# Second graph layer through a table of node messages, with slot masks for both gathers and GpSimd out of the loops

## What was changed

A tile of 125 sorted edges names at most seven neighbouring nodes here. The new kernel writes, once, how far an edge's node lies above the lowest of its tile, as seven mask rows in DRAM for layer 0. A gather is then a matmul with 7 rows in contraction, whose right side is a shifted window of the node table at an offset that TensorE's sequencer reads from SBUF, one per tile. For layer 1 it computes a table between the layers: the product of every node with the kernel for each of the 16 edge features (and the bias), in two float16 parts, 34 rows of 16 numbers per node, with one spare place in nine. The matmul of a tile contracts the edge's features (three rows of 16), nine mask rows and two rows of the bias with the window, and gives eight places of 16 numbers; the wrong places have a large number added, and three minimum operations in turn leave the right one. The edge features now have two float16 parts, with one scale for all edges that is found ahead of layer 0. Per block, 10 one-hots are kept in place of 7, ScalarE makes 8 in layer 1 in place of 15, VectorE 7 in place of 3; in layer 0 VectorE makes 16 in place of 14 and GpSimd none in place of 2. GpSimd only makes the nine masks of layer 1, some set-up tiles, and the spare places.

```diff
+    GROUP_AT = [0, 2, 4]
+    GROUP_TILES = [range(0, 8), range(8, 16), range(16, 25)]
...
+    SL = 7
+    W = 112
+    SHIFT7 = 9363
+    POS = S // LO * 9
+    WP = W // 8 * 9 + 9
+    ZP = SL + 1
...
-    ACT_TILES = [[1, 2, 1, 2, 1, 1, 1], [2, 2, 2, 3, 2, 2, 2]]
-    KEPT = [0, 1]
-    POOL_SUMS = [6]
-    DVE_SUMS = [k for k in range(NK) if k not in POOL_SUMS]
-    POOL_ONE_HOTS = [5, 6]
+    ACT_TILES = [[1, 2, 1, 2, 1, 1, 1], [1, 1, 2, 1, 1, 1, 1]]
+    KEPT = [1, 2, 1, 2, 1, 2, 1]
...
+            shifted = bass.AP(xtab_d.tensor, 0, [[2 * C, SL], [2 * C, NTX - SL + 1], [1, 2 * C]])
...
+            def load_slots(b, n, i):
+                z = L[0]
+                sp.wait_ge(z.gathered, slot_free(n))
+                sp.sem_inc(s_sp_waits, 1)
+                row = sp.value_load(offs[0][0:1, bass.ds(b * (T + 1) + T, 1)], min_val=0, max_val=NP * S)
+                sp.dma_start(mk[:, i, 0:BE], mask_d[0][:, bass.ds(b * BE, BE)]).then_inc(z.mask_in[i], 16)
+                sp.dma_start(xwin[:, i, 0:W * 2 * C].rearrange("p (w c) -> p w c", w=W), shifted[:, bass.ds(row, W), :]
+                             ).then_inc(z.win_in[i], 16)
...
+            def load_edges(b, n, i):
+                z = L[1]
+                sp.wait_ge(z.p_ready, n * NG + NG)
+                sp.sem_inc(s_sp_waits, 1)
+                for g, part in enumerate((0, 0, 1)):
+                    sp.dma_start(est[g * C:(g + 1) * C, i, 0:BE],
+                                 ef_d[part, :].rearrange("(c e) -> c e", c=C)[:, bass.ds(b * BE, BE)]
+                                 ).then_inc(z.edge_in[i], 16)
+            def load_masks(b, n, i):
+                z = L[1]
+                sp.dma_start(est[3 * C:3 * C + 9, i, 0:BE], mask_d[1][:, bass.ds(b * BE, BE)]).then_inc(z.mask_in[i], 16)
...
+                row = sp.value_load(offs[1][0:1, bass.ds(b * (T + 1) + T, 1)], min_val=0, max_val=NP * POS)
+                for at, rows in ((0, (0, 2 * C)), (2 * C, (0, C)), (3 * C + 9, (2 * C, 2 * C + 2))):
+                    sp.dma_start(ywin[at:at + rows[1] - rows[0], i, 0:WP, :], ytab_d[rows[0]:rows[1], bass.ds(row, WP), :]
+                                 ).then_inc(z.win_in[i], 16)
...
-            def halves(q, k, c):
-                z, m = L[1], CHUNKS[k]
-                pool.wait_ge(z.prod_ready, chunk_done(q))
-                pool.wait_ge(z.quart_ready, banks_free(q))
-                pool.sem_inc(s_pool_waits, 1)
-                nc.gpsimd.tensor_tensor(half[:, c, 0:m, :, :], prod[:, k, 0:m, :, 0:C // 2],
-                                        prod[:, k, 0:m, :, C // 2:C], ALU.add).then_inc(z.half_ready, 1)
...
-            def quarters(n, q, k, c):
...
-            def eighths(n, q, k):
...
-            def lows(q, k, c):
...
+                for s in range(9):
+                    if s == SL:
+                        pool.wait_ge(z.mask_out, r * 144 + 16 * SL)
+                        pool.sem_inc(s_pool_waits, 1)
+                    nc.gpsimd.tensor_scalar(mbuf[:, s % SL, 0:ME], mwork[:, 1, 0:ME], (32.0 + s if s < 8 else 32.0), MV,
+                                            (ALU.is_equal if s < 8 else ALU.is_lt), ALU.mult).then_inc(z.mask_made, 1)
+                    pool.wait_ge(z.mask_made, r * 9 + s + 1)
+                    pool.sem_inc(s_pool_waits, 1)
+                    nc.gpsimd.dma_start(mask_d[1][s, :].rearrange("(p n) -> p n", p=MP), mbuf[:, s % SL, 0:ME]
+                                        ).then_inc(z.mask_out, 16)
...
+            def copy_half(q, g):
+                z, m = L[1], len(GROUP_TILES[g])
+                act.wait_ge(z.p_ready, group_done(q))
+                act.wait_ge(z.min4_ready, group_free(q))
+                t = GROUP_TILES[g][0]
+                nc.scalar.copy(half[:, g, 0:m * 4 * C].rearrange("p (t n) -> p t n", t=m),
+                               pmsg[0:P, t * ZP * C:(t + m) * ZP * C].rearrange("p (t n) -> p t n", t=m)[:, :, 4 * C:]
+                               ).then_inc(z.half_ready, 1)
+            def highs(n, q, g):
+                z, m = L[1], len(GROUP_TILES[g])
+                act.wait_ge(z.msg_ready, group_done(q))
+                act.wait_ge(z.v_ready, ring_free(n * NK + last_of_group(g)))
+                nc.scalar.activation(mpart[:, g, 0:m, 0, :], msg[:, g, 0:m, :], ACT.Copy, scale=MS).then_inc(z.mh_ready, 1)
...
+            act.wait_ge(s_esc, 1)
+            over_passes(act, first0, step0)
...
+            for u in range(C // 2 + 1):
+                act.wait_ge(s_yp, u + 1)
+                if u < C // 2:
+                    nc.scalar.activation(ytab_nodes(2 * u, 2), made(u), ACT.Copy, scale=YS).then_inc(s_yh, 1)
+                else:
+                    nc.scalar.activation(ytab_nodes(2 * C, 1), made(u), ACT.Copy, scale=bsc[0:NP, 0:1]).then_inc(s_yh, 1)
...
+            def make_slots(z, r, link):
+                dve.wait_ge(z.mask_out, r * (16 * SL) + 16)
+                link(nc.vector.tensor_scalar(mwork[:, 0, 0:ME], rel[:], pstate[0:MP, 0:1], None, ALU.subtract))
+                for s in range(SL):
+                    nc.vector.tensor_scalar(mbuf[:, s, 0:ME], mwork[:, 0, 0:ME], float(s), MV, ALU.is_equal, ALU.mult
+                                            ).then_inc(z.mask_made, 1)
...
+            def one_hots(z, n, q, k, i):
                 dve.wait_ge(z.scattered, ring_free(q))
-                for a in range(KEPT[z.l] + ACT_TILES[z.l][k], CHUNKS[k] - (not z.l and k in POOL_ONE_HOTS)):
+                first = KEPT[k] + ACT_TILES[1][k] if z.l else ACT_TILES[0][k]
+                if not z.l and KEPT[k] > first:
+                    dve.wait_ge(z.kept_out[k], n * 16 + 16)
+                for a in range(first, CHUNKS[k]):
                     t = START[k] + a
                     nc.vector.tensor_scalar(hoh[:, k, a, :], iota_hi[:], hi8[:, i, t:t + 1], None, ALU.is_equal)
...
-            def products(n, q, k, i, c):
-                z = L[1]
-                if k == 0:
-                    dve.wait_ge(z.g_copied, block_done(n))
-                dve.wait_ge(z.b_ready, chunk_done(q))
-                dve.wait_ge(z.half_ready, ring_free(q))
-                t, m = START[k], CHUNKS[k]
-                nc.vector.tensor_tensor(
-                    prod[:, k, 0:m, :, :],
-                    ps[0:P, 2 + 2 * c:4 + 2 * c, :].rearrange("p a n -> p (a n)")[:, 0:m * C * C]
-                    .rearrange("p (t i j) -> p t i j", t=m, i=C),
-                    gsum[:, i, t:t + m, :].unsqueeze(2).broadcast_to([P, m, C, C]), ALU.mult).then_inc(z.prod_ready, 1)
-            def messages(n, q, k):
-                z, m = L[1], CHUNKS[k]
-                dve.wait_ge(z.quart_ready, chunk_done(q))
-                dve.wait_ge(z.ml_ready, ring_free(q))
-                nc.vector.tensor_reduce(msg[:, k, 0:m, :], quart[:, k, 0:m, :, :], AX.X, ALU.add
-                                        ).then_inc(z.msg_dve, 1)
...
+            def least(q, g):
+                z, m = L[1], len(GROUP_TILES[g])
+                t = GROUP_TILES[g][0]
+                dve.wait_ge(z.half_ready, group_done(q))
+                dve.wait_ge(z.mh_ready, group_free(q))
+                def tiles(ap, n):
+                    return ap[:, 0:m * n].rearrange("p (t n) -> p t n", t=m)
+                nc.vector.tensor_tensor(
+                    tiles(min4, 4 * C),
+                    pmsg[0:P, t * ZP * C:(t + m) * ZP * C].rearrange("p (t n) -> p t n", t=m)[:, :, 0:4 * C],
+                    tiles(half[:, g, :], 4 * C), ALU.min).then_inc(z.min4_ready, 1)
+                dve.wait_ge(z.min4_ready, group_done(q))
+                nc.vector.tensor_tensor(tiles(min2, 2 * C), tiles(min4, 4 * C)[:, :, 0:2 * C], tiles(min4, 4 * C)[:, :, 2 * C:],
+                                        ALU.min).then_inc(z.min2_ready, 1)
+                dve.wait_ge(z.min2_ready, group_done(q))
+                nc.vector.tensor_tensor(msg[:, g, 0:m, :], tiles(min2, 2 * C)[:, :, 0:C], tiles(min2, 2 * C)[:, :, C:],
+                                        ALU.min).then_inc(z.msg_ready, 1)
+            def lows(q, g):
+                z, m = L[1], len(GROUP_TILES[g])
+                dve.wait_ge(z.mh_ready, group_done(q))
+                nc.vector.scalar_tensor_tensor(mpart[:, g, 0:m, 1, :], msg[:, g, 0:m, :], MS, mpart[:, g, 0:m, 0, :],
+                                               ALU.mult, ALU.subtract).then_inc(z.ml_ready, 1)
...
+            def offsets_of(z, b, tiles):
+                pe.sem_inc(s_pe_waits, 1)
+                _, values = nc.values_load_multi_w_load_instructions(
+                    offs[z.l][0:1, bass.ds(b * (T + 1) + tiles[0], len(tiles))], engines=PE_ONLY, min_val=0,
+                    max_val=(W * 2 * C, WP * C)[z.l], skip_runtime_bounds_check_because="clamped on the chip")
+                return values
+            def gather(b, n, u, i):
+                z = L[0]
+                pe.wait_ge(z.mask_in[i], u * 16 + 16)
+                pe.wait_ge(z.win_in[i], u * 16 + 16)
```

(156 more changed lines are left out.)

1111 lines of the change are left out of this document (573 added, 538 removed).

## What the kernel has to compute

```python
# layer 0 (row = src, col = dst)
m = einsum('eu,ev,uvw->ew', x[src], x[dst], W_tp)
x = layernorm(x + (zeros.at[src].add(m)) @ weight.T + bias)
# layer 1
bond = (edge_attr_16 @ kernel + bias).reshape(E, 16, 16)
m = einsum('eij,ej->ei', bond, x[dst])
x = layernorm(x + segment_sum(m, src, 3125))
```

## Baseline

| what | before |
|---|---|
| median of three runs | 1106.98 us |
| profiled execution, and its span | 1106.21 us, 1104.5 us |
| VectorE busy | 1044.3 us (95%) |
| TensorE busy | 835.9 us (76%) |
| GpSimd busy | 815.7 us (74%) |
| ScalarE busy | 809.1 us (73%) |
| granted TensorE clock, 83 to 414 us (layer 0) | 1.00 |
| granted TensorE clock, 430 to 470 us (between the layers) | 0.63 |
| granted TensorE clock, 600 to 1050 us (layer 1) | 0.86 |
| last matmuls of the layer 0 scatter in the chain of waits | 408.81 to 419.4 us |
| next layer norm's last operation (`xn`) | 453.28 to 453.97 us |
| HBM traffic | 156.02 MB, 141 GB/s |

### Its profile

The page is one execution under the profiler, slowest core; times in us unless marked ns, Lnnn a source line. Parts: engine busy times, 40 slices in busy tenths (PEclk is TensorE's granted clock), DMA queues, the critical chain, the costliest instruction groups (busy, mean ns, idle before and its releaser), DMA issues.

```text
span 1104.5 us, 28861 instructions
## 1 busy us (share of the span) xinstructions
PE 835.9 (76%) x6672; PEld 490.0 (44%) x6672; DVE 1044.3 (95%) x1735; ACT 809.1 (73%) x1559; POOL 815.7 (74%) x982
## 2 busy tenths in 40 slices
PE   2588878888888787248788787878787878787875
PEld 2344444444444443124454454545454545454542
DVE  6799999999999997769999999999999999999996
ACT  1588777877877870157878887888788787878784
POOL 2465655646556560089999999999999999999995
PEclk9999999999999999578988898889888888988897
DMA  1576666666666654234435353535353535444440
GB/s 51 169 215 202 187 193 196 195 197 192 191 201 187 195 149 125 72 91 127 128 110 140 106 146 96 153 97 156 95 154 99 149 101 142 111 129 124 127 127 24
DMA packets 122418, 156.02 MB, mean 141 GB/s; under 512 B 25393, under 2 KB 109865, under 8 KB 122352
## 3 DMA queue, kind: packets, MB, share of 16 engines
q1 hardware_dynamic: 122385, 155.66, 49.9%
HBM read 114.52 MB, written 41.09 MB: 141 GB/s over the span
## 4 chain that ended last, share of the span: by engine, by line
DVE 24%; issue 16%; PE 12%; POOL 8%; DVEq 1%; POOLq 1%; ACT 1%; DMA 0%; SPq 0%; ACTq 0%
PE ps L1045 8%; DVE work L878 8%; DVE vst L866 8%; POOL work L557 4%; DVE msg L888 4%; POOL eighth L580 2%; PE ps L1032 2%; PE ps L1021 1%; DVE hoh L859 1%; DVE yq L973 1%; POOL work L570 1%; DVE work L969 1%; POOL msg L588 1%; ACT mpart L705 1%; POOL mpart L598 0%
## 5 line engine op out<-in xcount | busy, mean ns | idle before, releaser
L1045 PE MATMUL ps<-hoh,vst 125*128 125x392 f16 x3300 | 658.0, 349 | 206.5 <-DVE vst L866 195.8
L1045 PEld LDWEIGHTS ps<-hoh,vst 125*128 125x128 f16 x3300 | 309.3, 102 | 488.5 <-DVE vst L866 221.8
L683 ACT ACTIVATE habs<-iota_hi,nodes 125x392 f32<-125x392 f16 x792 | 452.8, 612 | 3.6 <-DVE nodes L843 1.9
L694 ACT ACTIVATE hoh<-habs 125x784 f16<-125x784 f32 (+2 forms) x462 | 346.2, 750 | 23.6 <-DMA one_hots_kept<-hoh 23.6
L557 POOL TENSOR_TENSOR work<-work 125x512 f32<-125x512 f32 (+1 forms) x231 | 315.0, 1364 | 56.8 <-issue 52.0
L878 DVE TENSOR_TENSOR work<-ps,gparts 125x1024 f32<-125x1024 f32 (+1 forms) x231 | 253.5, 1099 | 19.4 <-PE ps L1032 18.4
L859 DVE TENSOR_SCALAR hoh<-iota_hi,nodes 125x392 f16<-125x392 f16 x561 | 242.5, 465 | 0.1
L866 DVE TENSOR_TENSOR vst<-mpart,nodes 125x1024 f16<-125x1024 f16 (+1 forms) x231 | 222.8, 965 | 1.1 <-POOL mpart L598 1.1
L548 POOL TENSOR_SCALAR hoh<-iota_hi,nodes 125x392 f16<-125x392 f16 x66 | 103.5, 1574 | 135.7 <-PE ps L1045 135.7
L866 DVE TENSOR_TENSOR vst<-gparts,nodes 125x1024 f16<-125x1024 f16 (+1 forms) x231 | 156.1, 676 | 0.0
L570 POOL TENSOR_TENSOR work<-work 125x256 f32<-125x256 f32 (+1 forms) x231 | 154.8, 670 | 0.3 <-issue 0.3
(11 more groups left out here) (108 smaller groups left out, 351.9 us busy)
## 6 DMA issues: line engine op xcount, KB each, us to landing
dstb<-dst_scratch SPq DMA_DIRECT2D x68, 781.2 KB, 4.9
one_hots_kept<-hoh SPq DMA_DIRECT2D x231, 98.0 KB, 4.5
hoh<-one_hots_kept SPq DMA_DIRECT2D x231, 98.0 KB, 2.0
est<-edge_parts SPq DMA_DIRECT2D x70, 293.0 KB, 4.7
edge_parts<-eparts SPq DMA_DIRECT2D x33, 293.0 KB
nodes<-nodes_kept SPq DMA_DIRECT2D x35, 212.5 KB, 2.6
nodes_kept<-nodes SPq DMA_DIRECT2D x33, 212.5 KB, 3.6
efr<-in_edge_dram SPq DMA_DIRECT2D x33, 195.3 KB
```

Source lines behind the costliest of these rows:

```text
L683: ins = nc.scalar.activation(habs[:, c, a, :], iota_hi[:], ACT.Abs, bias=hi8[:, i, t:t + 1], scale=-1.0)
L694: nc.scalar.activation(hoh[:, k, KEPT[z.l]:KEPT[z.l] + m, :], habs[:, c, 0:m, :], ACT.Relu, bias=1.0, scale=-1.0).then_inc(z.hoh_act, 1)
L1045: ins = nc.tensor.matmul(acc, vst[:, k, a, g, :], hoh[:, k, a, :], start=False, stop=False, skip_group_check=True)
```

## Measured

New time over old: 1.0148, so slower.

The changed kernel took 1122.99 us (median of four, 1120.8 to 1124.99), beside 1106.57 us for the kernel before; the ratio is 1.0148 with a 95% interval of 1.0124 to 1.0171. The prediction was 965 us, faster. The change did give what it was meant to give in layer 1, and lost more than that elsewhere.

A forecast was written before the change was run, and what follows sets the result against it. VectorE bounded both layers; TensorE was to become layer 1's limit. Start 62 + layer 0 385 + between layers 67 + layer 1 440 + end 13 = 967 us; predicted 965, range 915 to 1045.

The forecast's parts named there:

- I leave layer 0 at 385 us: Layer 0: VectorE loses the window one-hot and largest edge, gains two one-hots; TensorE gets the offsets; 385 us in all.
- 11.6 us a block: Layer 0 before the change: VectorE bounds it, with 75 matmuls a block; 33 blocks take 383 us.
- The way to a slower kernel: Offsets read one after the other: 0.2 us each, 5 us on TensorE in 66 blocks, about 1300 us; slower: 0.09.
- Layer 1 at 13.3 us a block, 440 us: Layer 1: TensorE becomes the limit with the reading of 25 offsets, about 13.3 us a block, 440 us for 619.
- 10.9 us a block: Layer 1, TensorE: the scatter is kept, 262.2 us for 24 blocks or 10.9 us each.
- 144 columns and 2.4 us a block: Layer 1, TensorE: edge matrices (4.3 us) give way to 144 columns in place of 256, about 2.4 us.
- 11.5 us a block: Layer 1, VectorE: products out of PSUM go, minima and four one-hots come; about 11.5 us a block.
- The start at 62 us and 67 us between the layers: Start from about 39 to 62 us for scale and masks; between layers 56 to about 67 for the node table.
- the end: The stretch behind layer 1: stays at 13 us.

## Review

### Why the prediction was wrong

The main cause of the measured outcome is layer 0, 155.3 us longer (380.4 to 535.7), and there it is the reading of 25 offsets a block by TensorE and the use of 25 different ones. With the gather at fixed places and no reads, everything else kept, layer 0 took 334.1 us and the kernel 922.46 us, about 200 less than the 1122.99 of the change.

**"I leave layer 0 at 385 us": the step that failed.** The prediction had seen that TensorE would have to read 25 offsets a block, and gave that no time in its sum: VectorE was to stay the limit of layer 0 at its 11.6 us a block. TensorE was the limit, at 16.2 us a block (535.7 over 33), while VectorE was busy for 8.9 (293.17 over 33). The cost has three parts:

- The reads of every second block took 5.9 to 9.0 us in place of about 2.5, since their first offset lay 8 bytes past a multiple of 16. With the rows padded from 26 to 28 words layer 0 took 449.2 us and the kernel 1014.94: 86.5 us of the loss in layer 0, and 19.8 more in layer 1. A read holds all that stands behind it on TensorE; put one chunk earlier, it held that chunk's scatter until the read ended at 226.0 us. The granted clock was at one half behind the idle time, too (0.50 from 183 us on, ahead of the gather at 185.89).
- The 25 gathers took 3.27 us in place of the 0.78 us of the kernel before. A gather from a register that was read once a block took 0.79 us (layer 0 335.3 us, the kernel 922.11), so it is not the register in the matmul. What stands ahead of each when the 25 places differ is one register operation of 46 ns; that it sets the spacing of 131 ns was read from the traces, and agrees with the gather of 1.47 us where these operations ran while the scatter still did, but it was not run by itself.
- Behind such a run of widely spaced short matmuls the granted clock fell to one half. With the padded rows and the same gathers in groups of 8, 8 and 9 between the scatters, the clock over 100 to 350 us rose from 0.87 to 0.99 and layer 0 took 415.3 us, 33.9 less; part of that is the gathers themselves, busy for 88.4 us in place of 105.9.

The 80 us that remain between 415.3 and the 335.3 with one read a block are those of short reads and different places together; no run parts them.

The Trainium skill, in "Runtime: NRT & Kernel Launch", section "Instruction fetch mechanics", puts a register load at about 200 ns a register; the loads that this page is about come from HBM. This trace, with the offsets in SBUF, lies on both sides of it: 0.10 us a register where the address was a multiple of 16 bytes, 0.24 to 0.36 where it was not.

**The way to a slower kernel.** The prediction named the reading of offsets as the strongest such way, with 0.2 us each in all 66 blocks and 1300 us. The mechanism was right, and on average the length too: the 33 reads of layer 0 lasted 161 us in all and the 99 of layer 1 132 us, 0.18 us an offset. What the figure of 1300 had wrong is that all of this would be added. The short reads, near 0.1 us an offset, were covered by queued matmuls, and in layer 1, where the reads come in groups of eight or nine between scatters, so were most of the others. The row it leaned on, 1.64 us of SyncE's queue at 459.76, runs from one DMA issue to the end of the next and does not price a read. The trace of the kernel before does: its 66 such reads on SyncE took 0.26 to 0.46 us each, so the sum could have held a term for 25 of them. The prediction gave a slower kernel a chance of 0.09.

**Layer 1 at 13.3 us a block, 440 us.** The direction was right and the gain undersized: it took 389.5 us, 11.8 us a block, 223.8 less than before. TensorE is the limit, as forecast (371.60 busy of 389 us), but at a granted clock of 1.00, where the sum had taken the scatter at the 0.86 of the kernel before, 10.9 us a block; in the changed layer 1, 16 scatter matmuls took 2.82 us, or 8.8 us for 50. The sum had the new matmuls at 144 columns and 2.4 us a block; the kernel's have 128, and were busy for 2.7 (89.6 over 33). Its 10.9 and 2.4 already make the 13.3, so the reading of offsets stood at nothing here too. VectorE was forecast at 11.5 us a block and was busy for 10.2 (338.07 over 33): one-hots took 316 ns and spreads 684, in place of 743 and 987, with GpSimd out.

**The start at 62 us and 67 us between the layers.** They were 80.2 and 102.9. What the sum lacked is GpSimd's share. Between the layers it makes nine masks of 4.9 us one after the other, and the last of them landed at 706.1 us, when the node table that the sum had gone by was done on VectorE at 685.7. VectorE's operations on the way to that table were held beside the masks as well: the layer norm's scaling of 98x32 elements took 5.50 us there and 0.18 at the end of the kernel. With the nine masks made during layer 0, the stretch between fell to 72.5 us, near the 67 of the sum, but layer 0 grew by 30.9 and the kernel took 1122.44 us. In the start, three one-hots took 11.58 us beside GpSimd's fill of the windows (17.16 us from 62.03); that part was read from the trace, and not tried. The Trainium skill, "SBUF — State Buffer", section "Who interferes with whom", says that VectorE and GpSimd share one pair of ports as an exclusive lock, and that where a VectorE instruction in a two-port mode meets one of GpSimd, whoever issues first gets the pair for its whole instruction. The traces agree: with the masks in layer 0, two or three one-hots, 0.55 to 0.8 us elsewhere, lasted 5.4 to 5.9 us beside masks of 4.91 us.

The sum by stretches closes: 41.1 + 155.3 + 41.0 - 223.8 + 0.8 = 14.4 us, and the spans differ by 14.5. Against the forecast, the start was 18 us over, layer 0 151 over, the stretch between 36 over, layer 1 50 under and the end 2 under: 152 us in all from 967 to the span of 1119.0.

### What to carry to other kernels

An offset that a matrix engine reads from SBUF is work on its own queue, ahead of everything behind it: count the reads, pad the table so that each read starts at a multiple of 16 bytes (rows of 28 words in place of 26 here), and put a few of them between long matmuls rather than all in one place. Price the engine that gets the new work at its new rate in every stage, and not only the engine that is relieved; here the relieved one had 45% idle time (293.17 us busy of 536) in layer 0 and the kernel was slower. Work moved to GpSimd is not free because GpSimd idles: look at what VectorE does at the same time.

### What the runs showed of the hardware

- In layer 1, a read of 8 words into TensorE's registers took 0.59 us from an address at a multiple of 16 bytes and 1.95 us from one 8 bytes off; in layer 0, 25 words took about 2.5 and 5.9 to 9.0 us. TensorE's later work, whether it used the words or not, waited for the read to end (scatter at 226.24 us behind a read to 226.0).
- 25 matmuls with 7 rows and 32 columns, 131 ns apart, were followed by a clock of 1.2 GHz though the profile showed no idle time on TensorE (0.87 over 100 to 350 us with the padded rows). The same number 32 ns apart (0.97 over layer 0), or in groups of 8 and 9 between scatters (0.99), were not.
- A matmul whose operand's place is in a register costs no more than one with a fixed place (0.79 us for 25 either way) once the address is worked out; the arithmetic of 25 different places is partly hidden where matmuls are queued ahead of it (1.47 us for 25 with the read one chunk earlier).
